# Cross-attention scores by key from 32-row groups, two pairs of heads at a time, on four or two PSUM banks

## What was changed

In `weights`, each product of a piece now contracts over the 32 rows that hold its two heads, and the products of two pieces alternate between their row groups. The pieces of the first half lie in four banks (0 to 3), those of the second half in banks 0 and 1 in turn. The first half waits for no exponential; a pair of the second half waits for the exponentials that its two banks need. In the MLP, the order of the pieces, the two `attend` and the MLP's matmuls is another.

```diff
+        def weights_bank(p):
+            return p if p < PB else p % 2
@@ weights
-                for p in range(first, last):
-                    d, k = p // PB, p % PB
-                    if p >= 2:
-                        pe.wait_ge(ph["exp_done"][b], c * NP + p - 1)
+                for p in range(first, last, 2):
+                    d = p // PB
+                    if p >= PB:
+                        pe.wait_ge(ph["exp_done"][b], c * NP + (2 if p == PB else p))
                     for l, r in PRODUCTS:
-                        nc.tensor.matmul(bank(b, p % 2), kbd[:, l, b, d, k * P:(k + 1) * P], qT[b][:, r, d, :],
-                                         start=(l == 0 and r == 0), stop=False)
-                    nc.tensor.matmul(bank(b, p % 2), pick[:, p].rearrange("r e k -> r (e k)"), maxT[:, b, :],
-                                     start=False, stop=True).then_inc(ph["st_full"][b], 1)
+                        for e in range(2):
+                            k = p % PB + e
+                            rows = slice(32 * k, 32 * k + 32)
+                            nc.tensor.matmul(bank(b, weights_bank(p + e)), kbd[rows, l, b, d, k * P:(k + 1) * P],
+                                             qT[b][rows, r, d, :], start=(l == 0 and r == 0), stop=False)
+                    for e in range(2):
+                        nc.tensor.matmul(bank(b, weights_bank(p + e)), pick[:, p + e].rearrange("r e k -> r (e k)"),
+                                         maxT[:, b, :], start=False, stop=True).then_inc(ph["st_full"][b], 1)
@@ the MLP's loop on TensorE
                 hidden(c, b, 4)
                 if after:
-                    weights(px, n, e, 2, PB + 2)
+                    weights(px, n, e, 2, PB)
+                hidden(c, b, 5)
+                if after:
                     attend(px, 1, n, e, 0)
-                hidden(c, b, 5)
+                    weights(px, n, e, PB, PB + 2)
+                mlp_out(c, b, 1)
                 if after:
                     weights(px, n, e, PB + 2, NP)
-                mlp_out(c, b, 1)
                 if after:
                     attend(px, 1, n, e, 1)
                 hidden(c, b, 6)
@@ exponentials on ScalarE
-                    nc.scalar.activation(probs[:, p, :], bank(b, p % 2), ACT.Exp,
+                    nc.scalar.activation(probs[:, p, :], bank(b, weights_bank(p)), ACT.Exp,
                                          scale=SCALE).then_inc(px["exp_done"][b], 1)
```

More of the change, by code:

```diff
@@ L1070, in _ @@
                 if after:
-                    weights(px, n, e, 2, PB + 2)
-                    attend(px, 1, n, e, 0)
+                    weights(px, n, e, 2, PB)
                 hidden(c, b, 5)
                 if after:
+                    attend(px, 1, n, e, 0)
+                    weights(px, n, e, PB, PB + 2)
+                mlp_out(c, b, 1)
+                if after:
                     weights(px, n, e, PB + 2, NP)
-                mlp_out(c, b, 1)
                 if after:
```

## The computation

```python
# L0: x = x + proj(attention(ada_ln(x) @ Wq, ada_ln(ctx) @ Wkv))
scores = jnp.einsum('bqhd,bkhd->bhqk', q, k) / jnp.sqrt(jnp.float32(dh))
attn = jax.nn.softmax(scores, axis=-1)
out = jnp.einsum('bhqk,bkhd->bqhd', attn, v).reshape(B, Lq, H)
return x_q + (out @ Wp + bp)
# L1:
xn = ada_ln(x, t_emb, ln1_g, ln1_b, aff1_w, aff1_b)
x = x + mha(xn, xn, xn, ...)        # self-attention, 1024 keys
x = x + mha(x, u, u, ...)           # cross-attention, 64 keys
xn = ada_ln(x, t_emb, ln2_g, ln2_b, aff2_w, aff2_b)
x = x + gelu(xn @ ffn_w1 + ffn_b1) @ ffn_w2 + ffn_b2
```

## Where the time went without the edit

| | |
|---|---|
| time, median of 3 runs | 851.88 us (851.76 to 853.18) |
| profiled execution, its own time | 858.12 us |
| its span | 856.5 us |
| TensorE busy | 763.8 us (89%) |
| VectorE busy | 612.6 us (72%) |
| ScalarE busy | 422.6 us (49%) |
| chain that ended last, by engine | PE 68%, DVE 13%, ACT 10% |
| the chain's share of L685, L687, L696, L699 | 5%, 2%, 2%, 1% |
| L685 matmuls (three products) | 192, 60.9 us busy, 443 ns mean |
| L1604 exponentials | 64, 37.6 us busy, 598 ns mean |
| L1196 reciprocals | 16, 53.6 us busy, 3352 ns mean |
| mean granted TensorE clock | 0.92 |

### Its profile

One profiled execution on the slowest core, in us unless ns is written; L12 is line 12 of the kernel. 1 busy time (PEld: TensorE's weight loads), 2 busy tenths in 40 slices (PEclk: granted clock), 3 DMA queues, 4 the chain that ended last, 5 costly groups with the idle time before them and its releaser, 6 DMA issues.

```text
span 856.5 us, 12245 instructions
## 1 busy us (share of the span) xinstructions
PE 763.8 (89%) x4190; PEld 438.3 (51%) x4190; DVE 612.6 (72%) x847; ACT 422.6 (49%) x753; POOL 149.1 (17%) x144
## 2 busy tenths in 40 slices
PE   5888888697999999999999999988886999998988
PEld 4665655485343333333333333324344768787677
DVE  6848766765997898889788989835028666697653
ACT  2233232332006777777677777775541453524521
POOL 6430221121550000000000002201100404004020
PEclk9799999899556999999799999997798999999999
DMA  8400000136943151515133333210121000000000
GB/s 233 162 1 0 1 2 1 58 138 213 230 99 71 32 126 50 124 49 122 51 92 81 88 85 85 55 64 4 33 95 30 22 1 25 1 1 25 1 25 26
DMA packets 25438, 55.72 MB, mean 65 GB/s; under 512 B 4114, under 2 KB 11460, under 8 KB 23860
## 3 DMA queue, kind: packets, MB, share of 16 engines
q1 hardware_dynamic: 22788, 47.62, 20.7%
q0 software_dynamic: 2608, 7.54, 2.9%
HBM read 27.42 MB, written 14.81 MB: 49 GB/s over the span
## 4 chain that ended last, share of the span: by engine, by line
PE 68%; DVE 13%; ACT 10%; DMA 3%; issue 2%; POOL 1%; SPq 1%; POOLq 0%; ACTq 0%; DVEq 0%
PE ps L639 17%; PE ps L880 16%; PE ps L894 15%; ACT probs L1679 7%; PE ps L1007 5%; PE ps L685 5%; PE ps L860 4%; DVE negmax_g L1456 3%; DVE negmax L1167 2%; DMA x_tok<-in_x_dram 2%; PE ps L696 2%; PE ps L687 2%; DVE tmp L1196 2%; PE ps L699 1%; POOL xT L501 1%
## 5 line engine op out<-in xcount | busy, mean ns | idle before, releaser
L1456 DVE TENSOR_REDUCE negmax_g<-ps 128x1 f32<-128x1024 f32 x256 | 302.8, 1220 | 50.2 <-PE ps L860 47.5
L1679 ACT ACTIVATE probs<-ps 128x512 f32<-128x512 f32 x512 | 265.9, 605 | 140.3 <-PE ps L880 86.3
L880 PE MATMUL ps<-qs,ks 50*128 50x512 f32 x510 | 196.5, 475 | 22.9 <-ACT probs L1679 18.0
L860 PE MATMUL ps<-ka,qa 48*128 48x512 f32 x448 | 186.0, 490 | 0.6 <-DVE negmax_g L1456 0.6
L880 PEld LDWEIGHTS ps<-qs,ks 50*128 50x128 f32 x510 | 86.0, 193 | 188.2 <-ACT probs L1679 152.4
L894 PE MATMUL ps<-probs,v_grp 128*32 128x512 f32 x1024 | 144.4, 637 | 0.0
L860 PEld LDWEIGHTS ps<-ka,qa 48*128 48x128 f32 x448 | 78.8, 196 | 13.0 <-DVE negmax_g L1456 5.9
L685 PE MATMUL ps<-qT,kbd 128*128 128x512 f32 x192 | 60.9, 443 | 4.3 <-ACT maxT L1593 4.2
L1196 DVE RECIPROCAL tmp<-ps 128x512 f32<-128x512 f32 x16 | 53.6, 3352 | 11.2 <-PE ps L699 11.2
L549 POOL DMA_DIRECT2D att_sums<-sums x16 | 8.8, 553 | 301.2 <-ACT sums L1686 301.2
L501 POOL TENSOR_TENSOR xT<-xh,xT 128x512 fp32r<-128x512 f32 x32 | 40.3, 1281 | 114.0 <-ACT xh L1571 104.1
(11 more groups left out here) (177 smaller groups left out, 862.2 us busy)
## 6 DMA issues: line engine op xcount, KB each, us to landing
qs<-qa SPq DMA_DIRECT2D x14, 384.0 KB, 6.4
ks<-ka SPq DMA_DIRECT2D x14, 384.0 KB, 7.3
q_parts<-parts SPq DMA_DIRECT2D x8, 512.0 KB, 3.8
k_parts<-parts SPq DMA_DIRECT2D x8, 512.0 KB, 5.1
att_sums<-sums POOLq DMA_DIRECT2D x16, 256.0 KB, 2.7
qa<-q_parts SPq DMA_DIRECT2D x28, 128.0 KB, 3.1
ka<-k_parts SPq DMA_DIRECT2D x28, 128.0 KB, 2.8
x_tok<-in_x_dram SPq DMA_DIRECT2D x4, 512.0 KB, 11.9
```

What stands on the lines that cost most here:

```text
L860: mm = nc.tensor.matmul(ps[:, 4 + 2 * h + k, :], q_at[rows, slot, q * P:(q + 1) * P], k_at[rows, slot, k * CH:(k + 1) * CH], start=True, s ...
L880: nc.tensor.matmul(ps[:, score_bank(u), :], ks[b][rows, j // 2, kb * P:(kb + 1) * P], qs[b][rows, j // 2, ch * CH:(ch + 1) * CH], start=Tr ...
L1456: nc.vector.tensor_reduce(negmax_g[:, h * QT // 2 + at:h * QT // 2 + at + 1], ps[:, 4 + 2 * h:6 + 2 * h, :].rearrange("p a n -> p (a n)"), ...
L1679: nc.scalar.activation(probs[:, (s % 2) * HG + heads_of(half)[i], :], ps[:, score_bank(u), :], ACT.Exp, scale=SCALE).then_inc(sa_exp_done, 1)
```

## Expected

TensorE, nearly always busy, was taken to pace the first half of the heads, not ScalarE. Gains of 4.5 us (five units) and 4.8 us (three MLP units) gave 851.9 - 9.3 = 842.6 us, 8 in 10 between 837.5 and 850.5.

## Timing with the edit

The kernel now needs 2.5% more time.

| | before | after |
|---|---|---|
| time, median of 4 runs each | 852.53 us (851.76 to 858.46) | 874.19 us (872.52 to 874.55) |
| ratio after to before | | 1.0247 (95%: 1.0194 to 1.0301) |
| profiled execution, its own time | 858.12 us | 873.92 us |
| its span | 856.5 us | 872.2 us |
| TensorE busy | 763.8 us | 764.2 us |

The kernel is slower by 21.7 us in the medians, 15.7 us in the spans of the two profiled executions; 842.6 us was forecast. The products did become much shorter, and TensorE's busy time did not fall at all: other matmuls became longer.

A forecast was written before the change was run, and what follows sets the result against it.

The forecast's parts named there:

- The 32-row products of two pieces run side by side.: Score pieces: two stream side by side, as self-attention matmuls on different row halves do, starting together at 400.37.
- A pair costs 1.2 to 1.5 us instead of 1.88.: Score pieces: two pieces streamed together on 32 rows each take TensorE 1.2 to 1.5 us, not 1.88.
- The first half of the heads saves 1.0 us.: First half, four banks: fourth exponential ends 3.7 us after the first matmul, not 4.7; 1.0 us saved.
- The second half loses up to 0.3 us.: Second half, two banks: last pair waits for both previous exponentials, 5.0 us against 4.7; up to 0.3 us lost.
- The unit behind the self-attention gains 0.9 us.: Unit behind the self-attention: about 0.9 us gained, as in each of the first stage's four units.
- the five units for which the forecast had a gain of 4.5 us: First stage's four units and the one behind the self-attention: about 0.9 us each, 4.5 us together.
- Each MLP unit gains 1.6 us, as its saving of up to 2.7 counts.: Three units inside the MLP: TensorE's saving of up to 2.7 us counts, less a wait; 1.6 us each.
- one wait of the second `attend`, for the reciprocal: MLP units: second attend, without MLP matmuls ahead, still needs the 3.36 us reciprocal, which ended 1.4 us before it started.
- a term that the sum put at nothing: Cost of the other matmuls: the prediction gives no change for it, and its sum holds no such entry.
- the 4.8 us for the three MLP units: Three units inside the MLP: 1.6 us gained each, 4.8 us of the forecast's 9.3.
- The way named to the other side: 32-row matmuls not side by side: pair 1.88 us, about 859 us; slower by over 0.2% had chance 0.12.

The follow-up runs named there:

- the last two experiments: Changed kernel with the first cross-attention's pieces made as before, 864.44 us; changed kernel as it is, 873.61 us; kernel before beside them 855.6 us.

## Review

### Why the prediction was wrong

The forecast was 842.6 us, a gain of 9.3; measured were 874.19 us against 852.53, ratio 1.0247 (1.0194 to 1.0301). The main cause is TensorE's clock. Behind the 32-row products the granted clock falls from its upper level (2.4 GHz) to its lower (1.2 GHz), and the matmuls that follow run at half pace. In the first cross-attention the mean clock was 0.84 instead of 0.94 and the stretch 184.3 us long instead of 170.8; seven of the eight blocks of `attend` matmuls with V took 1.93 us or more where they had taken 1.06. These 13.5 us are most of the 15.7 us between the two profiled spans; the unit behind the self-attention added 5.7 us at a clock of 0.62 instead of 0.89, the MLP stage 1.8, and the untouched self-attention was 5.2 us shorter. Making that first stage's pieces alone as before (all rows, one after the other, two banks) brought the stretch to 167.1 us (182.5 for the changed kernel beside it) and the kernel from 873.61 to 864.44 us, about half of the way to the 855.6 us of the kernel before in the same comparison.

That it is the cut to 32 rows and not the idle time was shown from both sides. With the kernel before changed in nothing but the contraction, from 128 to 32 rows, TensorE idled for 26.2 us of the first stretch (27.0 before), the clock fell to 0.81 and the kernel took 906.99 us against 857.52. With all rows back in the changed kernel, which kept waits of 0.96 us ahead of `attend` (0.75 to 0.96 with 32 rows) and idled for 32.8 us, the clock was 0.96 and all eight `attend` took 1.06 or 1.07 us; the kernel took 868.06 us, a time that alone would not decide, as its pairs were longer. The Trainium skill, "TensorE: Matmul & The Clock Gate", Part 1, says that a block sets the clock "based on how busy the PE has been recently"; the idle time that the profile counts does not order these cases (31.9 us at a clock of 0.84 in the changed kernel, 32.8 us at 0.96 with full rows), and the measurement decides.

What it is about the 32-row products is not shown. Fewer rows at work is one reading. Another is the turns between 32-row products and the 96-row pick, which cost time that the profile does not count as idle (a piece took 1.22 us instead of 0.94 at the upper clock). No run had 32-row products without these turns. The maximum tiles, nearly all of them 48-row matmuls, ran at a clock of 0.50 to 0.53, which speaks for the first reading but does not settle it.

Point by point:

- *The 32-row products of two pieces run side by side.* Right: six took 0.96 us, as three of 128 rows had.
- *A pair costs 1.2 to 1.5 us instead of 1.88.* Right at the upper clock: 1.43 us. Of this, the turn from 32 rows to the 96-row pick and back takes part: alone, three 32-row products and their pick cost 1.22 us, three 128-row ones and theirs 0.94, both at the upper clock. The Trainium skill, "TensorEngine Tiling (Array Packing)", Key Properties, says that changing the tiling mode drains TensorE; the trace agrees in direction, with 0.28 us for a piece.
- *The first half of the heads saves 1.0 us.* Right up to `attend`: 3.9 us from first product to `attend` against 4.76. Then the two blocks of `attend` took 3.6 us instead of 1.9, and the saving was gone twice over.
- *The second half loses up to 0.3 us.* Right up to `attend`: from its first product (130.07) to `attend` (135.05) it is 5.0 us against 4.64. Here too `attend` then ran at half pace.
- *The unit behind the self-attention gains 0.9 us.* Wrong for the same reason: its `attend` also took 1.93 us, the stretch around it went from 29.9 to 35.6 us and its clock from 0.89 to 0.62. With full rows in the same order its `attend` took 1.06 and 1.07 us and the clock was 0.89. So the two stretches with the five units for which the forecast had a gain of 4.5 us cost 19.2 us (13.5 and 5.7).
- *Each MLP unit gains 1.6 us, as its saving of up to 2.7 counts.* Wrong by 2.1 us: 54.59 us against 54.06. Here the clock stayed up (`attend` 1.06 us). The forecast named one wait of the second `attend`, for the reciprocal; that one did not come about, since the reciprocal ended at 765.16 and `attend` started at 767.32. It missed three others that the new order makes: the last pair stood 0.95 us for the two exponentials before it, the second `attend` 0.96 us for the last two, with no MLP matmuls left between to cover them, and the output projection 0.60 us for VectorE behind the second reciprocal. With the old order put back and the pairs kept, a unit took 52.96 us.

The step that failed first is a term that the sum put at nothing without a reason: what the shorter products do to the cost of all the other matmuls. All durations were taken from rows at the upper clock, and nothing was asked about what would keep it there; in its place the two stretches outside the MLP stage lost 13.5 and 5.7 us, net of what the pairs saved. The second that failed is the 4.8 us for the three MLP units, where the waits that the new order uncovers took back the saving and more (1.8 us lost over the stage). The way named to the other side (the products not running beside one another, 859 us) was not what happened.

### What to carry to other kernels

Cutting a matmul to fewer rows of the array was not free here, at the same number of columns: look at the granted clock of the stretch before and after, and at the duration of an untouched matmul group next to the edited one; where that doubles, as `attend` did here from 1.06 to 1.93 us, look at the clock before the edit's own cost. Try first the smallest part of such a change (here the row slice alone, one line), as it tells at once. And when work between two waits is shortened or moved, name for each wait what covered it, since what had covered it may be what was moved away.

### What the runs showed of the hardware that was not expected

- The kernel before, idle for about as long, kept a clock of 0.94 over its first stretch, with all eight `attend` at 1.06 or 1.07 us; 32-row products on their own brought it to 0.81 over the stretch, side by side in pairs to 0.84. In the maximum tiles, nearly all 48-row matmuls, with 90% of the stretch busy, the clock was 0.50 to 0.53 in every profile of this study, before and after.
- In the MLP stage, where full-row matmuls surround the pairs, the changed kernel kept 0.99 in both of its profiles, yet with that stage unchanged and only the first cross-attention put back, the second `attend` fell to 1.83 and 1.94 us in two of its three units. With single 32-row pieces instead of pairs the first `attend` took 1.94 us in two of three and 1.63 in the third.
- Fillers of full rows in the gaps brought the clock of the first stretch only to 0.89, with `attend` anywhere from 1.06 to 1.94 us.
- The self-attention, the same instructions in all eight profiles, took 367.3 to 378.9 us, at a clock of 0.96 in the shortest and 0.92 in the longest. The repeated runs of the kernel before spread from 842.57 to 865.11 us beside the last two experiments; the clock in this stretch is the part of it that a trace shows. Whether what runs earlier sets it stays open.
